# The order of four engines inside a slot of two attention stacks

## The diff under test

Orders within a slot are changed, and no arithmetic. TensorE runs the output product of a behind the first transpose of p instead of the second, and the other transposes stand one place later. ScalarE evicts the first probabilities ahead of the second exponential, squares the last k ahead of the norms of the first group, evicts the two outputs in the order 0, 1, and evicts the last v behind the first q. VectorE makes both sums of probabilities ahead of the rotations, and both first sums of squares ahead of attention's first normalisation. `score_maxima` is split from `shift_scores`, with the same order of instructions. GpSimd makes a layer's rotation tables at the end of the slot before, and the load of their input is issued ahead of that of the projection weights.

```diff
--- before.py
+++ after.py
@@ -774,10 +774,10 @@
             def load_projection(layer):
 
                 p = layer % 2
+                wait(sp, rots_done, layer - 1)
+                sp.dma_start(scale_in[:, p, :, :], scales[layer % LAYERS]).then_inc(scale_at[p], 16)
                 wait(sp, proj_full, count(6, HALVES * (layer - 2) + 1, 5))
                 sp.dma_start(wqkv[:, p, :], w_qkv[layer % LAYERS]).then_inc(wqkv_in[p], 16)
-                wait(sp, rots_done, layer - 1)
-                sp.dma_start(scale_in[:, p, :, :], scales[layer % LAYERS]).then_inc(scale_at[p], 16)
 
             def load_ffn(layer):
 
@@ -1021,20 +1021,21 @@
                         keep_clock(pe, 8 * alone, SPARE_STACK)
                     if p is not None:
                         transpose_qk(p, 0)
+                    if a is not None:
+                        out_product(a)
+                    if p is not None:
                         transpose_qk(p, 1)
-                    if a is not None:
-                        out_product(a)
-                    if p is not None:
-                        transpose_qk(p, 2)
                     if a is not None:
                         keep_clock(pe, 7 * alone, SPARE_STACK)
                         means(a, 0)
                         keep_clock(pe, 5 * alone, SPARE_STACK)
                     if p is not None:
-                        transpose_qk(p, 3)
+                        transpose_qk(p, 2)
                     if a is not None:
                         means(a, 1)
                         keep_clock(pe, 12 * alone, SPARE_STACK)
+                    if p is not None:
+                        transpose_qk(p, 3)
 
         @block.scalar
         def _(act):
@@ -1136,8 +1137,8 @@
                         act.preload_act_table_set("natural_log_exp_and_others")
                     if a is not None:
                         exps(a, 0)
+                        probs_out(a, 0)
                         exps(a, 1)
-                        probs_out(a, 0)
                     if p is not None:
                         fill(p, 0)
                         fill(p, 1)
@@ -1146,16 +1147,16 @@
                     if p is not None:
                         fill(p, 2)
                         fill(p, 3)
+                        fill(p, 4)
                         norms(p, 0)
-                        fill(p, 4)
+                    if a is not None:
+                        out_out(a, 0)
+                        out_out(a, 1)
+                    if p is not None:
+                        qk_out(p, 0)
                         fill(p, 5)
-                    if a is not None:
-                        out_out(a, 1)
-                        out_out(a, 0)
-                    if p is not None:
-                        qk_out(p, 0)
+                        norms(p, 1)
                         qk_out(p, 1)
-                        norms(p, 1)
                     if a is not None:
                         ffn_square(a)
                     if p is not None:
@@ -1227,12 +1228,15 @@
                 dve.wait_ge(ssq_done, count(4, s, 2 * u + 1))
                 dve.tensor_scalar(ssq[:, u, :, :], ssq[:, u, :, :], NORM_FLOOR, LN_SHIFT, ALU.max, ALU.mult).then_inc(clamp_done, 1)
 
-            def shift_scores(s, u):
+            def score_maxima(s, u):
 
                 dve.wait_ge(s_full, count(2, s, u))
                 for e in range(2):
                     s3 = bank_s[e][:, 0:256].rearrange("p (c k) -> p c k", c=GROUP_PAIRS)
                     dve.tensor_reduce(smax[:, u, e, :], s3, AX.X, ALU.max).then_inc(max_done, 1)
+
+            def shift_scores(s, u):
+
                 wait(dve, prob_done, count(2, s - 1, u))
                 d = diff[:, u, :].rearrange("p (c e k) -> p c e k", c=GROUP_PAIRS, e=2)
                 for e in range(2):
@@ -1313,26 +1317,28 @@
                     if f is not None:
                         normalize(f)
                     if a is not None:
+                        score_maxima(a, 0)
                         shift_scores(a, 0)
                     if f is not None:
                         gate(f)
                     if a is not None:
+                        score_maxima(a, 1)
                         shift_scores(a, 1)
                     if f is not None:
                         ffn_out(f)
                     if a is not None:
                         prob_sums(a, 0)
+                        prob_sums(a, 1)
                     if p is not None:
                         rotate(p, 0)
                         rotate(p, 1)
                         square_sums(p, 0)
-                    if a is not None:
-                        prob_sums(a, 1)
+                        square_sums(p, 1)
+                    if a is not None:
                         out_norm(a, 0)
                     if p is not None:
-                        square_sums(p, 1)
+                        rotate(p, 2)
                         clamp(p, 0)
-                        rotate(p, 2)
                     if a is not None:
                         out_norm(a, 1)
                     if p is not None:
@@ -1385,8 +1391,8 @@
                     if a is not None:
                         scale_scores(a, 0)
                         scale_scores(a, 1)
-                    if p is not None and p % HALVES == 0:
-                        layer_tables(p // HALVES)
+                    if p == 0:
+                        layer_tables(0)
                     if p is not None:
                         turn(p, 0)
                         turn(p, 1)
@@ -1394,6 +1400,8 @@
                         turn(p, 2)
                         turn(p, 3)
                         norm_keys(p, 1)
+                        if p % HALVES and p // HALVES + 1 < stacks * LAYERS:
+                            layer_tables(p // HALVES + 1)
     return nc
```

More of the change, by code:

```diff
@@ L1023, in _ @@
                         transpose_qk(p, 0)
-                        transpose_qk(p, 1)
                     if a is not None:
@@ L1027, in _ @@
                     if p is not None:
-                        transpose_qk(p, 2)
+                        transpose_qk(p, 1)
                     if a is not None:
@@ L1148, in _ @@
                         fill(p, 3)
+                        fill(p, 4)
                         norms(p, 0)
-                        fill(p, 4)
-                        fill(p, 5)
                     if a is not None:
+                        out_out(a, 0)
                         out_out(a, 1)
-                        out_out(a, 0)
                     if p is not None:
                         qk_out(p, 0)
+                        fill(p, 5)
+                        norms(p, 1)
                         qk_out(p, 1)
-                        norms(p, 1)
                     if a is not None:
```

## The computation

```python
def attn_layer(x, Wqkv, qs, ksc, Wo):          # x: 256 x 128, 16 heads of 64, windows of 32
    q, k, v = split(x @ Wqkv)
    q = l2norm(q) * qs;  k = l2norm(k) * ksc
    q = q * cos * scale + rotate_half(q) * sin * scale
    k = k * cos / scale + rotate_half(k) * sin / scale
    out = local_attention(q, k, v)             # softmax(8 q k^T, masked) v, own window and the one before
    return out @ Wo
def ffn_layer(x, g, bln, W1, b1, W2, b2):
    a, gate = split((layernorm(x) * g + bln) @ W1 + b1)
    return a * gelu(gate) @ W2 + b2
for i in range(6):
    x = attn_layer(shift_tokens(x), ...) + x
    x = ffn_layer(shift_tokens(x), ...) + x
# whole: x += 0.5 stack(norm(x));  x += memory(norm(x));  x += 0.5 stack(norm(x))
```

## The kernel as it stood

| what | before |
|---|---|
| three runs | 920.28 us median (919.47 to 923.63) |
| the profiled execution | 918.92 us, span 917.1 us on the slowest core |
| TensorE busy | 757.2 us, 83% of the span |
| VectorE busy | 661.4 us, 72% |
| ScalarE busy | 477.4 us, 52% |
| GpSimd busy | 343.4 us, 37% |
| square of a projection, ScalarE line 1066 | 590 ns each |
| product of the rotation, VectorE lines 1212 and 1216 | 685 and 681 ns each |
| sum of squares, VectorE line 1224 | 676 ns each |
| scaling of scores, GpSimd line 1366 | 1,044 ns each |
| granted TensorE clock, mean of a core | 0.811 to 0.818 |

### Profiler output for the unedited kernel

The page is one execution under the profiler, slowest core; times in us unless marked ns, Lnnn a source line. Parts: engine busy times, 40 slices in busy tenths (PEclk is TensorE's granted clock), DMA queues, the critical chain, the costliest instruction groups (busy, mean ns, idle before and its releaser), DMA issues.

```text
span 917.1 us, 24675 instructions; the slowest of 8 cores (913.2 to 917.1 us)
## 1 busy us (share of the span) xinstructions
PE 757.2 (83%) x9226; PEld 523.2 (57%) x9226; DVE 661.4 (72%) x2343; ACT 477.4 (52%) x1209; POOL 343.4 (37%) x592
## 2 busy tenths in 40 slices
PE   4888888888888668878788888877788888888887
PEld 1466655656667445556555655554455666566566
DVE  3677677677773888888878887884677776767774
ACT  2466666666663224444444444443466666666664
POOL 2444444444442642232223222222444444444440
PEclk9799999999999755555555555556799999999999
DMA  8414261525260000000000000000425152515230
GB/s 246 113 43 124 50 173 46 169 52 162 69 187 3 1 0 1 1 1 0 1 1 0 1 1 1 1 1 0 131 47 171 46 172 50 171 46 171 52 85 8
DMA packets 41855, 59.59 MB, mean 65 GB/s; under 512 B 8588, under 2 KB 27016, under 8 KB 40200
## 3 DMA queue, kind: packets, MB, share of 16 engines
q1 hardware_dynamic: 41736, 58.01, 23.0%
HBM read 34.26 MB, written 0.13 MB: 38 GB/s over the span
## 4 chain that ended last, share of the span: by engine, by line
DVE 26%; issue 16%; PE 12%; ACT 7%; POOL 6%; POOLq 0%; DVEq 0%; ACTq 0%
DVE poly L495 5%; PE bank_o L605 4%; DVE cap L499 4%; DVE res L528 3%; ACT root L626 3%; POOL diff L1366 3%; DVE prod L1216 3%; DVE bank_o L488 2%; PE bank_s L571 2%; PE bank_p L571 2%; DVE ssq L1224 2%; PE bank_p L864 1%; POOL turned L1378 1%; DVE prod L1212 1%; DVE fac L499 1%
## 5 line engine op out<-in xcount | busy, mean ns | idle before, releaser
L605 PE MATMUL bank_o<-terms,ones 128*128 128x40 f32 x512 | 162.8, 424 | 58.9 <-POOL terms L712 43.8
L605 PEld LDWEIGHTS bank_o<-terms,ones 128*128 128x128 f32 x512 | 127.4, 313 | 113.6 <-POOL terms L712 82.8
L864 PE MATMUL bank_p<-wqkv,xs 128*128 128x512 f32 x288 | 154.0, 645 | 26.9 <-DVE prod L1216 18.6
L1372 POOL TENSOR_TENSOR turned<-prod 128x512 f32<-128x512 f32 x96 | 121.3, 1274 | 75.5 <-DVE prod L1216 75.5
L712 POOL TENSOR_TENSOR terms<-fac 128x20 f32<-128x20 f32 x254 | 56.9, 224 | 192.5 <-DVE fac L499 191.3
L633 ACT ACTIVATE w_rows<-cap,res 128x20 f32<-128x20 f32 x256 | 80.0, 313 | 83.3 <-DVE cap L499 74.1
L1366 POOL TENSOR_TENSOR diff<-diff,rnorm 128x512 f32<-128x512 f32 x48 | 50.1, 1044 | 150.8 <-DVE diff L1241 150.8
L864 PEld LDWEIGHTS bank_p<-wqkv,xs 128*128 128x128 f32 x288 | 48.3, 194 | 89.4 <-DVE prod L1216 52.3
L626 ACT ACTIVATE root<-res 128x1 f32<-128x1 f32 x256 | 51.9, 203 | 88.2 <-DVE res L528 88.2
L1212 DVE TENSOR_TENSOR prod<-bank_p,rots 128x512 f32<-128x512 f32 x96 | 65.8, 685 | 33.3 <-ACT sq L1066 32.9
L1378 POOL TENSOR_TENSOR turned<-turned,rnorm 128x512 f32<-128x512 f32 x48 | 50.1, 1044 | 75.1 <-ACT rnorm L1074 75.1
(11 more groups left out here) (229 smaller groups left out, 1421.7 us busy)
## 6 DMA issues: line engine op xcount, KB each, us to landing
v<-v_rows SPq DMA_DIRECT2D x360, 64.0 KB
wqkv<-in_w_qkv SPq DMA_DIRECT2D x12, 1536.0 KB, 9.3
wo<-in_w_o SPq DMA_DIRECT2D x12, 512.0 KB, 5.4
w<-in_w SPq DMA_DIRECT2D x12, 341.0 KB
scale_in<-in_scales SPq DMA_DIRECT2D x12, 128.0 KB, 9.2
w<-in_w SPq DMA_DIRECT2D x12, 128.0 KB
const<-in_consts SPq DMA_DIRECT2D x1, 706.0 KB, 6.4
w<-in_w SPq DMA_DIRECT2D x12, 42.5 KB
```

Source lines behind the costliest of these rows:

```text
L605: pe.matmul(bank_o[t % 2][:, 0:ROW], g.ones[:, :], g.terms[:, t, :], start=True, stop=True).then_inc(coef_full, 1)
L864: pe.matmul(bank_p[i % 2][:, :], xs[:, HALF * j:HALF * j + HALF], wqkv[:, p, at:at + GROUP], start=True, stop=True).then_inc(proj_full, 1)
L1372: pool.tensor_tensor(turned[:, n, :], prod[:, n % 2, 0, :], prod[:, n % 2, 1, :], ALU.add).then_inc(turned_done, 1)
```

## A guess before measuring

A ring of waits, with neither TensorE nor VectorE full, was taken to set the 21.95 us slot. Twenty-two slots at 0.85 us give 19 us; 920 less 19 is 901, forecast as 902 us, range 893 to 913.

## Measured

The kernel now needs 2.6% less time.

The kernel after took 896.95 us (median of 4 runs, 896.36 to 897.86) against 920.0 us (median of 4 runs, 919.47 to 923.63): a ratio of 0.9742, 95% interval 0.9715 to 0.9769, so about 23 us or 2.6% less. The forecast was 902 us, with a range of 893 to 913.

A forecast was written before the change was run, and what follows sets the result against it.

The forecast's parts named there:

- Main cause: VectorE behind the first rotation: shorter by second sum and reciprocal, about 0.9 us; third rotation from 729.75 to near 728.7.
- The first rotation 0.15 us earlier: Ahead of the rotations: eviction moves into a wait, VectorE's sum and reciprocal come first; gain perhaps 0.15 us.
- The output product 0.88 us earlier: Slot end on TensorE: output product starts near 733.0 instead of 733.88, also getting past one turn of k.
- The late turn (transpose) of k costs nothing: Ahead of the next scores: last turn of k stands there, but scores wait for table load and normalisation; no loss.
- The rotation tables are worth nothing by themselves: GpSimd: the tables move from its busy stretch to an idle one, worth nothing by themselves.
- 22 slots at 0.85 us: Slots with both attention and projection: means 0.85 to 0.9 us earlier; 22 times 0.85 us is 19 us.
- The strongest way to slower: Second exponential behind first probabilities' turn, late k turn delaying scores: 0.5 us lost per slot, 931 us; slower chance 0.07.

The follow-up runs named there:

- The end of the slot alone: Kernel before with output product behind one transpose, other transposes later, outputs evicted in order 0, 1, last v evicted behind first q: 913.87 us.
- The two parts that were run alone: Kernel before with VectorE's new order and ScalarE's earlier last square, 904.87 us; kernel before with only the slot end's transposes and evictions reordered, 913.87 us.

## Looking back

### Why the prediction was right on the direction and low on the size

- **Main cause, foreseen.** VectorE was the limit between the first and the third rotation. With the second sum of probabilities moved out of that stretch, and the clamp behind the rotation, it fell from 5.28 to 4.33 us, which is 0.95 of the 1.3 us that a slot gained; the forecast was about 0.9 us from the first rotation's place on. VectorE's order together with ScalarE's early last square, alone in the kernel before, took the usual slot from 21.9 to 21.0 us and the time from 920.0 to 904.87 us. It needs both: with VectorE's order alone the kernel took 914.46 us, since the fourth rotation then waited for its square.
- **The first rotation 0.15 us earlier: failed.** It came 0.08 us later in its slot. The second sum and its reciprocal took the place of the eviction and square between exponential and rotation: 0.99 us after, 1.01 before, where the forecast's own figures (about 0.9 us in place of 1.01) gave 0.1 and not 0.15. And the exponential itself ended 0.10 us later. With the exponentials put back into the old order the rotation stood at the same place and the time was the same within the interval (895.39 us): the early eviction bought nothing.
- **The output product 0.88 us earlier: mis-sized.** It came 1.23 us earlier. The third rotation gave less than forecast (0.87 us, not 1.05), but the way from there to the product, on which the forecast gave back 0.17 us, gained 0.36. The forecast named the turn of k and the value eviction that no longer stand ahead of the product, and put no gain on them. The timeline shows it: before, ScalarE ran three evictions in a row ahead of the product (from 732.25, 732.74 and 733.22); after, one is left behind the turn of the second output. The end of the slot alone, in the kernel before, cut the stretch from the fourth rotation to the product from 2.27 to 1.82 us, and took 913.87 us.
- **The late turn (transpose) of k costs nothing: nearly so.** The second exponential ended 8.78 us into the slot before and 8.87 with the end of the slot alone changed, and the first rotation stood at 9.79 and 9.87: about 0.1 us lost in each slot.
- **The rotation tables are worth nothing by themselves: consistent.** The two parts that were run alone make 0.9 + 0.4 = 1.3 us a slot, as does the whole change. The tables alone weren't tried.
- **22 slots at 0.85 us: two errors that cancel in part.** The slot gained 1.30 us, which would make 28.6 us and 891.4 us. But the sum had no term for the loads of projection weights: TensorE now stops within a run of products while a load moves, 0.6 to 2.6 us in the sixth slot of the first stack, and on one core of eight the clock fell behind that stop. With most of the loads cut the kernel after took 891.63 us, close to that sum, and the kernel before was unchanged at 919.59 us. So the slots gained about half as much again as forecast, and the loads took 5.3 us back. That 896.95 us lies within the range is in part luck: without the loads' cost the time, 891.63 us, is below its lower end of 893.
- **The strongest way to slower didn't come.** The second exponential did not wait for the turn of probabilities: their eviction ended ahead of it (708.08 + 0.60 against 708.82). Of the later scores, 0.1 us of delay came and not 0.5.

### What to carry to other kernels

In a ring of engines, moving work pays where its engine is the last wait: the same 0.9 us pair on VectorE was free ahead of the rotations, where ScalarE filled the same time, and costly between them. Move the partner's instruction as well: the clamp's new place only paid fully once ScalarE's square no longer stood behind the norms that need the clamp. And when work moves, follow the transfers that wait for it: here a load of 1.5 MB was issued behind an eviction that now came later, in a shorter slot, and met products that had run behind it. Only the comparison of all slots on all cores showed it, as most of them looked the same.

### What the hardware showed that was not expected

TensorE can stop inside a run of like products with no wait named: 0.6 to 2.6 us on the eight cores, at the same product of the program, the 56th of 64, while 1.5 MB of weights moved. Behind the stop of 2.00 us on core 5 the granted clock fell from 1.00 to 0.52 (2.4 to 1.2 GHz) for some 3.5 us, and one projection of two products took 1.91 us instead of 1.05. It is not a rule: behind the longer stop of 2.55 us on core 1 the clock stayed at 1.00.

The stops follow a count. The traces of the eight kernels, eight cores each, have 124 stops of more than 0.2 us inside a run of like instructions with no engine named, the longest 3.65 us. Counted in all of TensorE's recorded instructions from the start of the program (products, weight loads and semaphores), every one stands 187 or 188 beyond a multiple of 256, and every one ended 1.2 to 1.7 us after the end of a packet of queue q8. TensorE has 18,788 such records, which is 257 for each of the 73 packets.

The profile shows these 73 instruction packets of 1.20 MB on queue q8, which is 16.4 KB each. The Trainium skill, "Runtime: NRT & Kernel Launch", section on instruction fetch mechanics, says that an engine's instructions are refilled in blocks of 16 KiB through a DMA queue of its sequencer while it executes, at a cost that is mostly hidden. The packet size agrees, and so does the even spacing of the stops. The cost was hidden in the usual slots; it was not in the slots with a stop. The Trainium skill, "Trainium Kernel Development and Optimization", Key Constraints, says that DMAs issued from the SP, ACT and POOL queues all run on the same 16 DMA engines and interleave. The load is issued from SP, and the 0.75 share of the DMA engines in the stretch with the gap fits that; that the packets of q8 wait for these same engines is not shown, only that the packet of this slot begins 3.3 us earlier, as a mean over the cores, when the load is cut.
